# One counter for the exponentials, plain products in unit 14, results by ScalarE and a new order of the work

## The diff under test

Four things. All exponentials count up one semaphore instead of one per score bank, so that VectorE's reciprocal waits once instead of four times; the mask product and the seeding of the scores wait for the last reciprocal alone. Unit 14 (B6) takes plain fp32 products for the output projection, the convolution and pooling; its low parts fall away. The last results of units 13, 14 and of the first graph of 15 are made by ScalarE in two steps (subtract the centre, multiply by the root) instead of by VectorE in one, and for these VectorE makes the centre with the sign turned. And the order of the work on all four engines is new: below, the step and the end of TensorE, and the ends of ScalarE and VectorE; starts and steps of the others change in the same manner.

```diff
-PLAIN = 15
+PLAIN = 14
+BY_ACT = ((13, 0), (14, 0), (15, 0))
 LAST_LAG = 6
...
         max_ready = [sem(f"max_ready{g}") for g in range(GROUPS)]
-        exp_done = [sem(f"exp_done{g}") for g in range(GROUPS)]
+        exp_done = sem("exp_done")
         seeded = [sem(f"seeded{g}") for g in range(GROUPS)]
         inv_ready = [sem(f"inv_ready{b}") for b in range(NB)]
...
+        def result_done(p, part=0):
+            u = unit_of["B", p]
+            at = BY_ACT.index((u, part)) if (u, part) in BY_ACT else None
+            if at is not None:
+                return result_by_act, at + 1
+            ahead = [x for x in BY_ACT if x < (u, part)]
+            return normed["D"], p + 1 + part - len(ahead)
...
                 else:
-                    for b in IN_PSUM:
-                        pe.wait_ge(inv_ready[b], u)
+                    pe.wait_ge(inv_ready[NB - 1], u)
                 for g in range(GROUPS):
                     if u > 0 and g in SEEDED:
                         continue
-                    if u > 0:
-                        pe.wait_ge(exp_done[g], NB * u)
                     mm(scores[g][:], ident_bf[:], mask[units[u][0]][:].rearrange("p a b -> p (a b)"),
...
             def step(u):
-                if is_unit(u - 2, "A"): output(u - 2)
-                if is_unit(u, "A"): project(u, 1, "k")
+                if is_unit(u, "B"): project_v(u)
+                if is_unit(u, "B"): score_mask(u)
+                if is_unit(u - 5, "B"): pool_product(u - 5)
+                if is_unit(u + 1, "B"): transpose_input(u + 1)
                 if is_unit(u - 1, "B"): probs_transpose(u - 1, 1)
-                if is_unit(u, "B"): project(u, 0, "q")
-                if is_unit(u, "B"): project(u, 1, "k")
-                if is_unit(u - 2, "B"): output(u - 2)
-                if is_unit(u + 1, "B"): transpose_input(u + 1)
-                if is_unit(u - 5, "B"): pool_product(u - 5)
-                if is_unit(u, "B"): project_v(u)
+                if is_unit(u - 1, "A"): probs_transpose(u - 1, 0)
+                if is_unit(u - 1, "A"): probs_transpose(u - 1, 2)
                 if is_unit(u - 1, "A"): probs_transpose(u - 1, 1)
+                if is_unit(u, "B"): score(u, 0)
                 if is_unit(u, "A"): score_mask(u)
-                if is_unit(u - 1, "A"): probs_transpose(u - 1, 0)
-                if is_unit(u, "B"): score_mask(u)
-                if is_unit(u, "B"): score(u, 0)
                 if is_unit(u, "B"): score(u, 1)
                 if is_unit(u - 1, "B"): probs_transpose(u - 1, 0)
+                if is_unit(u, "A"): score(u, 0)
                 if is_unit(u, "B"): score(u, 2)
                 if is_unit(u, "B"): score(u, 3)
-                if is_unit(u - 1, "A"): probs_transpose(u - 1, 2)
-                if is_unit(u, "A"): score(u, 0)
+                if is_unit(u - 1, "A"): probs_transpose(u - 1, 3)
                 if is_unit(u, "A"): score(u, 1)
                 if is_unit(u, "A"): score(u, 2)
-                if is_unit(u - 1, "A"): probs_transpose(u - 1, 3)
                 if is_unit(u, "A"): score(u, 3)
+                if is_unit(u - 1, "A"): values(u - 1)
+                if is_unit(u - 1, "B"): probs_transpose(u - 1, 2)
+                if is_unit(u - 2, "B"): mix(u - 2)
                 if is_unit(u - 1, "B"): probs_transpose(u - 1, 3)
-                if is_unit(u - 1, "A"): values(u - 1)
-                if is_unit(u - 2, "B"): mix(u - 2)
-                if is_unit(u - 1, "B"): probs_transpose(u - 1, 2)
+                if is_unit(u, "A"): project_v(u)
                 if is_unit(u - 3, "B"): convolve(u - 3)
-                if is_unit(u, "A"): project_v(u)
+                if is_unit(u + 1, "A"): project(u + 1, 0, "q")
                 if is_unit(u - 1, "B"): values(u - 1)
-                if is_unit(u + 1, "A"): project(u + 1, 0, "q")
+                if is_unit(u - 1, "A"): output(u - 1)
+                if is_unit(u + 1, "B"): project(u + 1, 0, "q")
+                if is_unit(u + 1, "B"): project(u + 1, 1, "k")
+                if is_unit(u - 1, "B"): output(u - 1)
+                if is_unit(u + 1, "A"): project(u + 1, 1, "k")
             for u in steps:
...
             probs_transpose(last_unit - 1, 3)
             values(last_unit - 1)
+            pool_product(last_unit - 4)
             mix(last_unit - 2)
-            pool_product(last_unit - 4)
             output(last_unit - 1)
+            project_v(last_unit)
+            probs_transpose(last_unit, 0)
             convolve(last_unit - 2)
-            probs_transpose(last_unit, 0)
-            project_v(last_unit)
             probs_transpose(last_unit, 1)
             mix(last_unit - 1)
             values(last_unit)
             output(last_unit)
             probs_transpose(last_unit, 3)
             probs_transpose(last_unit, 2)
-            keep_warm(1)
             convolve(last_unit - 1)
             values(last_unit, 1)
+            pool_product(last_unit - 2)
+            output(last_unit, 1)
+            mix(last_unit)
+            convolve(last_unit)
             keep_warm(1)
-            output(last_unit, 1)
-            pool_product(last_unit - 2)
+            mix(last_unit, 1)
+            pool_product(last_unit - 1)
+            convolve(last_unit, 1)
+            keep_warm(1)
+            pool_product(last_unit)
             keep_warm(2)
-            mix(last_unit)
             keep_warm(2)
-            convolve(last_unit)
+            pool_product(last_unit, 1)
             keep_warm(2)
-            pool_product(last_unit - 1)
-            mix(last_unit, 1)
-            convolve(last_unit, 1)
-            pool_product(last_unit)
             keep_warm(5)
             keep_warm(1)
-            pool_product(last_unit, 1)
...
+                last.then_inc(exp_done, 1)
             def seed_scores(u, g):
                 if u == 0:
                     return
-                act.wait_ge(exp_done[g], NB * u)
-                for b in IN_PSUM:
-                    act.wait_ge(inv_ready[b], u)
+                act.wait_ge(inv_ready[NB - 1], u)
                 nc.scalar.copy(scores[g][:], mask[units[u][0]][:].rearrange("p a b -> p (a b)")).then_inc(seeded[g], 1)
...
+            def result_by_scalar(u, part=0):
+                p, turn = units[u][1], BY_ACT.index((u, part)) + 1
+                act.wait_ge(centre_ready, p + 1 + part)
+                act.wait_ge(rstd_ready["D"], p + 1 + part)
+                if p >= 2 and part == 0:
+                    act.wait_ge(result_stored[p % 2], 16 * (p // 2))
+                for b in graphs(u, part):
+                    last = nc.scalar.activation(result[p % 2][:, b, :], x_in("D", p)[:, b, :], ACT.Identity,
+                                                bias=centre_D[p % 2][:, b:b + 1])
+                last.then_inc(centred_D_ready, 1)
+                act.wait_ge(centred_D_ready, turn)
+                for b in graphs(u, part):
+                    last = nc.scalar.activation(result[p % 2][:, b, :], result[p % 2][:, b, :], ACT.Identity,
+                                                scale=rstd("D", p)[:, b:b + 1])
+                last.then_inc(result_by_act, 1)
...
+            heads_hi(last_unit)
             mix_hi(last_unit - 1)
-            heads_hi(last_unit)
+            save_probs(last_unit, 3)
             save_probs(last_unit, 2)
             save_pool_hi(last_unit - 2)
-            save_probs(last_unit, 3)
             heads_hi(last_unit, 1)
+            pool_rectify(last_unit - 2)
             mix_hi(last_unit)
-            save_pool_hi(last_unit - 1)
-            pool_rectify(last_unit - 2)
+            result_by_scalar(last_unit - 2)
             mix_hi(last_unit, 1)
             pool_rectify(last_unit - 1)
+            result_by_scalar(last_unit - 1)
             pool_rectify(last_unit)
+            result_by_scalar(last_unit)
             pool_rectify(last_unit, 1)
...
             def invert(u, b):
-                for g in range(GROUPS):
-                    dve.wait_ge(exp_done[g], NB * u + b + 1)
+                dve.wait_ge(exp_done, (NB * u + b + 1) * GROUPS)
                 nc.vector.reciprocal(inv_denom[u % 2][:, b, :].rearrange("p (c g) -> p c g", c=FC), sums_of(u, b)
                                      ).then_inc(inv_ready[b], 1)
...
-                    dve.wait_ge(normed["D"], p - 1)
+                    dve.wait_ge(*result_done(p - 2))
+                if (u, part) in BY_ACT:
+                    of = span(u, part)
+                    stt(out=minus_sum[:, of], in0=mean_var("D", p)[:, of, 0], scalar=-1.0, in1=pool_relu[:, of],
+                        op0=ALU.mult, op1=ALU.subtract).then_inc(minus_sum_ready, 1)
+                    dve.wait_ge(minus_sum_ready, BY_ACT.index((u, part)) + 1)
+                    tt(centre_D[p % 2][:, of], minus_sum[:, of], pool_relu[:, of], ALU.add).then_inc(centre_ready, 1)
+                    return
...
             def normalise_d(u, part=0):
```

(120 more changed lines are left out.)

231 lines of the change are left out of this document (102 added, 129 removed).

## The computation

```python
# x: (128 graphs, 128 nodes, 256), adj: (128, 128), shared
x = layernorm(x + L0(x, adj))    # o = attention(x) @ w_proj + b; L0 = o + layernorm(o) * gamma + beta
x = layernorm(x + L1(x, adj))    # attention with biases; scores + (1 - adj) * -1e9
x = layernorm(x + L2(x, adj))    # (D^-1/2 adj D^-1/2) @ (x @ W) + bias
x = layernorm(x + L3(x))         # A = adj @ x, C = adj @ x + b
#   L3: out[n] = max over m of relu(A[m] + C[n] - A[n]), which is relu(max(A) + b)

def attention(x):                # 8 heads of 32 columns
    s = q @ k.T / sqrt(32); s = where(adj == 0, -inf, s)
    return softmax(s) @ v
```

## Baseline

| what | value |
|---|---|
| time, median of 3 | 225.35 us (225.27 to 246.7) |
| profiled execution, time | 226.39 us |
| its span, slowest core | 224.6 us (cores 222.3 to 224.6) |
| TensorE (PE) busy | 213.3 us, 95% |
| ScalarE (ACT) busy | 193.5 us, 86% |
| VectorE (DVE) busy | 182.1 us, 81% |
| GpSimd (POOL) busy | 146.7 us, 65% |
| chain that ended last | PE 38%, ACT 19%, POOL 18%, DVE 13%, issue 9% |

### Its profile

How to read it: one execution, slowest core, us unless ns; L and a number is a source line. 1 busy time by engine, 2 the same in 40 slices (tenths; PEclk the granted TensorE clock), 3 DMA queues, 4 the chain that set the end, 5 groups by cost and what they waited for, 6 DMA issues and landing times.

```text
span 224.6 us, 6580 instructions; the slowest of 8 cores (222.3 to 224.6 us)
## 1 busy us (share of the span) xinstructions
PE 213.3 (95%) x2327; PEld 184.3 (82%) x2327; DVE 182.1 (81%) x501; ACT 193.5 (86%) x739; POOL 146.7 (65%) x162
## 2 busy tenths in 40 slices
PE   7979999899999999999999999999999999999981
PEld 2768798788798989988997899898998979788740
DVE  1440797798988768887999798998899999899995
ACT  4568999999999999999899999999998989995311
POOL 3155467686846693779578775889474937768761
PEclk9996999999999999999999999999999999999997
DMA  6994020023000300022000100010000100001112
GB/s 148 289 291 151 1 96 1 3 50 96 3 0 3 93 3 3 3 47 50 0 3 4 48 3 0 3 48 3 0 4 0 50 1 3 0 4 48 49 48 93
DMA packets 5072, 9.80 MB, mean 44 GB/s; under 512 B 560, under 2 KB 944, under 8 KB 5040
## 3 DMA queue, kind: packets, MB, share of 16 engines
q1 hardware_dynamic: 5040, 9.38, 14.0%
HBM read 7.28 MB, written 2.10 MB: 42 GB/s over the span
## 4 chain that ended last, share of the span: by engine, by line
PE 38%; ACT 19%; POOL 18%; DVE 13%; issue 9%; DVEq 0%; POOLq 0%; ACTq 0%
ACT probs L822 11%; PE ring L400 9%; POOL probs L1465 8%; PE ring L456 6%; PE ring L416 5%; PE ring L481 5%; PE scores L446 4%; PE ring L469 3%; ACT pT L838 3%; PE scores L334 2%; POOL resid_C L1434 2%; POOL pool_lo L1471 2%; PE scores L432 2%; POOL resid_B L1434 2%; DVE stats_C L1136 1%
## 5 line engine op out<-in xcount | busy, mean ns | idle before, releaser
L1465 POOL TENSOR_TENSOR probs<-probs,inv_denom 128x512 f32<-128x512 f32 x64 | 67.2, 1064 | 39.6 <-DVE inv_denom L1102 39.6
L822 ACT ACTIVATE probs<-scores,neg_max 128x128 f32<-128x128 f32 x256 | 87.6, 472 | 3.2 <-DVE neg_max L1096 2.2
L822 ACT ACTIVATION_READ_ACCUMULATOR probs<-scores,neg_max 128x1 f32 x256 | 67.2, 282 | 0.0
L1096 DVE TENSOR_REDUCE neg_max<-scores 128x4 f32<-128x512 f32 x64 | 40.2, 682 | 3.5 <-PE scores L446 3.3
L838 ACT COPY pT<-ring 128x512 f32<-128x512 f32 x64 | 37.8, 651 | 5.0 <-PE ring L456 5.0
L456 PE MATMUL ring<-ident,probs 128*128 128x128 f32 x256 | 36.5, 278 | 1.9 <-POOL probs L1465 1.9
L456 PEld LDWEIGHTS ring<-ident,probs 128*128 128x128 f32 x256 | 28.8, 141 | 6.3 <-issue 2.8
L446 PEld LDWEIGHTS scores<-kT,qT 32*128 32x128 f32 x512 | 17.2, 186 | 4.5 <-issue 4.0
L446 PE MATMUL scores<-kT,qT 32*128 32x128 f32 x512 | 20.3, 283 | 0.0
L469 PE MATMUL ring<-pT,v 128*32 128x128 f32 x512 | 18.7, 277 | 0.0
L1102 DVE RECIPROCAL inv_denom<-scores 128x8 f32<-128x8 f32 x32 | 6.6, 206 | 14.8 <-ACT probs L822 14.3
(11 more groups left out here) (159 smaller groups left out, 593.4 us busy)
## 6 DMA issues: line engine op xcount, KB each, us to landing
x_turned<-in_x_turned SPq DMA_DIRECT2D x8, 256.0 KB, 3.5
x_in_A<-in_x SPq DMA_DIRECT2D x8, 256.0 KB, 3.3
out<-result SPq DMA_DIRECT2D x7, 256.0 KB, 2.0
stage_A<-in_w_A SPq DMA_DIRECT2D x4, 256.0 KB, 5.1
stage_B<-in_w_B SPq DMA_DIRECT2D x2, 512.0 KB, 8.3
later_rows<-in_later_rows SPq DMA_DIRECT2D x1, 388.0 KB, 10.0
first_rows<-in_first_rows SPq DMA_DIRECT2D x1, 256.0 KB, 6.4
stage_conv<-in_w_conv SPq DMA_DIRECT2D x1, 256.0 KB, 11.0
```

The source lines that it names most:

```text
L822: last = nc.scalar.activation(probs[s][:, b, h, :], scores[g][:, slot * P:(slot + 1) * P], ACT.Exp, bias=neg_max[s][:, g, slot:slot + 1], ...
L1096: nc.vector.tensor_reduce(neg_max[u % 2][:, g, :], scores[g][:].rearrange("p (n k) -> p n k", k=P), AX_X, ALU.max, negate=True).then_inc(m ...
L1465: tt(probs_, probs_, by, ALU.mult).then_inc(probs_ready[b * FC + c], 1)
```

## On the chip

Change in run time: -1.3%.

The kernel after takes 222.56 us (222.25 to 222.85, 4 runs), before 225.87 us in the same comparison (225.35 in the three runs named above). Some executions run in a slower state, as one of 246.7 us did among the four that give 225.87 us; all ratios leave these out. The ratio is 0.9867, 95% interval 0.984 to 0.9894: 2.4 to 3.6 us faster. The forecast was 222.0 us, range 218.8 to 225.6. The profiled execution took 222.66 us; its spans are 220.0 to 220.9 us, before 222.3 to 224.6.

A forecast was written before the change was run, and what follows sets the result against it. The prediction took TensorE to bound most of the kernel, with VectorE in the chain that ends last. From 225.35 us it took 2.45 us for the tail and 0.9 us for counter and order: 222.0 us, range 218.8 to 225.6 us.

The forecast's parts named there:

- Where the kernel is bound: Middle and end: TensorE without idle time from 140 to 180 us; from 212 us the chain ending last runs through VectorE.
- TensorE gains nothing by plain products: Unit 14 on TensorE: split product of two graphs about 2.5 us busy, plain about 2.1 us, so hardly shorter.
- The results by ScalarE: Tail: results leaving VectorE save 0.7 us at 215.72 us and about 0.55 us of delay before the last centre.
- The plain products' own share: Tail, unit 14: the second VectorE subtraction and GpSimd's pool_lo fall away, counted as 0.6 us each.
- Counter and order: Whole kernel: single counter and new order together estimated at 0.9 us; the reciprocals' 14.8 us of idling stays.
- The other side: 13 middle and late units: exponentials or transposes wait for GpSimd's scaling, 0.4 us each, giving back 5.2 us, ending at 227.2 us.

The follow-up runs named there:

- three parts in the old order: Kernel before with one exponential counter, unit 14 in plain products and results of units 13, 14 and first graph of 15 by ScalarE, order otherwise old: 227.4 us, ratio 1.009.

## Review

### Why the forecast of 222.0 us held, and which of its terms did not

The change makes the kernel 2.4 to 3.6 us faster (225.87 to 222.56 us, ratio 0.9867). The main cause lies at the end of the program, here the time from the last row maximum of unit 15 to the end of the span, a mean over cores: with the results of units 13, 14 and the first of 15 given back to VectorE, the end took 29.13 us, as in the kernel before (29.11), against 27.72 with them on ScalarE. Those are 1.4 of the 2.35 us by which the mean core got shorter (without the one core of before that had lost its clock). The other 0.98 us lie ahead of the end: 0.36 from the new start, measured with only the order up to the values of unit 0 changed (unit 15 done at 193.28 us instead of 193.64), and 0.77 in the middle from unit 2 to unit 15, of which 0.29 came with the counter in the old order. The two add up to 0.15 us too much, within the spread of the cores.

**Where the kernel is bound.** The forecast said that the middle is TensorE's and only the last stretch VectorE's. That held: both kernels have TensorE busy for 39.9 to 40.0 of 40 us from 140 to 180 us, and the middle gave 0.77 us in 157. At the end VectorE was busy for 9.46 of the last 12.6 us on core 3, and work taken from it there shortened the program.

**TensorE gains nothing by plain products.** Forecast was about 2.1 us for a plain product of two graphs in place of 2.5 us busy. The trace after has 2.0 us for it, and the middle was as long with unit 14 in split products (156.14 us) as with plain ones (156.19).

**The results by ScalarE: 0.7 + 0.55 = 1.25 us.** The forecast took the pair of results ahead of the input of the last normalisation as 0.7 us, and the three ahead of the last centre as 0.55 us of delay. This step held in mechanism and nearly in size. The end got 1.41 us longer with the results back on VectorE. On core 0, counted from the last row maximum, the pair cost 0.79 us and the three another 0.37; the last 0.2 us lie behind the last result, where the forecast had nothing. ScalarE's two steps of 0.91 us are slower than VectorE's 0.73 and cost nothing that the trace shows, as ScalarE had the time: even with them it was busy for 6.50 of the last 12.6 us.

**The plain products' own share: 0.6 + 0.6 us.** The forecast counted 0.6 us for a subtraction that VectorE no longer makes and 0.6 us for pool_lo, the low part of the pooling input, which GpSimd no longer makes. This term was mis-sized. With plain products, the counter and the new order, but the results on VectorE, the end was 29.13 us against 29.11: on balance they gave the end nothing. The step assumed that work taken off VectorE and GpSimd counts singly. It doesn't: with split products in the new order the end was 3.5 us longer (2.9 us on the cores that kept their clock), because the pool product waits for pool_lo in front of the last convolution. The plain product pays for the place in which the order puts it. What it would be worth in the old order by itself was not measured.

**Counter and order: 0.9 us, an estimate.** Up to unit 15 it measured 0.98 us, 0.36 of which came from the start, which the forecast didn't look at. The forecast also took the 14.8 us for which VectorE idles ahead of its reciprocals as given; they fell to 10.5, mostly with the new order.

**How the sum came out near.** The forecast's sum was 3.35 us, the mean core got 2.35 us shorter, and the excess is the 1.2 us of the plain products less 0.2 us in the other terms. That the time came out at 222.56 us, so near to 222.0, was in part luck: against the 1.2 us that were not there stood 0.4 to 1.0 us by which the time, that of the slowest core, fell more than the mean core, and the forecast had no term for that.

**The start, which the forecast had left out.** Before, TensorE waited up to 1.93 us in one piece ahead of the first transpose of the probabilities, and a core could lose its clock there: 0.66 granted from 16 to 20 us (down to the lower level, 0.50) on core 7, which came 1.5 us later to unit 1 than the mean of the others, while the time is that of the slowest core. After, the wait is in two pieces, of 0.64 and 0.99 us on core 7 and of 0.65 and 1.09 at most on the others, and all 8 cores have 1.00. With the value product of unit 0 put back in the kernel after, the second wait was 2.4 us in one piece (the first stayed at 0.64), four of eight cores fell to the lower clock in the profile and at least one did in each of 10 executions, and the time was 225.13 us, the whole gain lost. Of these 2.6 us, 0.9 reached even three cores that kept their clock; core 6, which lost it, was another 2.0 us late. In the kernel before the loss was rarer, 5 of 38 executions, and the new start alone gave 0.5 us (ratio 0.9976, 0.9959 to 0.9993) and not the 1.5 of that one trace. The Trainium skill (TensorE: Matmul & The Clock Gate, Part 1: The HAM clock gate) says that the monitor behind the clock runs freely and doesn't start with the kernel. The traces agree in so far as the same wait of 2.4 us took the clock of core 6 and not of core 7.

**The other side.** The forecast's way to 227.2 us was new waits for GpSimd's scaling in the middle; they did not come, the middle got shorter. The real risk was elsewhere: the three parts in the old order took 227.4 us, since VectorE waited 1.48 us for a buffer from which ScalarE still made results, and TensorE 2.23 us behind it.

What stays open: the mean core got 2.35 us shorter and the time 2.7 to 3.3 us, by which median of the kernel before one takes (225.27 to 225.87). The difference goes to the slowest core, and how much of it is the clock at the start is not shown: the new start alone gave 0.5 us (interval 0.2 to 0.9), of which 0.36 reached the mean core without any loss of the clock.

### What to carry to other kernels

Work can be moved to a slower engine that has time: 1.82 us on ScalarE instead of 0.73 on VectorE, and 1.4 us of the program less. But ask first what holds its inputs: the same move at another place in the old order held a buffer, and the end came out 2.2 us longer, about 0.4 of it from a lower clock behind the wait. And where a kernel runs on several cores, look for TensorE's longest wait on each core and not only on the slowest: one wait of 2.4 us in place of 1.0 took back the whole gain of a change.

### What the runs showed of the hardware

Waits of TensorE of less than 2 us went with a fall to the lower clock on single cores: 1.93 us on core 7 of the kernel before (granted 0.66 from 16 to 20 us), 1.28 us behind one of 0.48 on core 1 of the kernel before with the value product of unit 0 moved ahead of the first transpose (0.52 from 20 to 22 us), and 0.85 us behind one of 0.53 on five of eight cores with unit 14 in split products (0.60 from 214 to 218 us on core 6). The length of a wait did not decide it alone. With the three parts in the old order, 1.98 and 1.97 us left cores 2 and 4 at 1.00, and 2.4 us took the clock of four cores of eight when the value product was put back in the kernel after. Waits of 0.64 or 0.65 and 0.97 to 1.09 us, about 5 us apart at the start, took it on none of 32 cores: those of the kernel after, of the new start alone, and of the kernel after with results by VectorE or unit 14 split.

The lower clock costs where TensorE is at work again: with unit 14 in split products a convolution of four matmul records took 1.91 us on core 6, where four such records take 1.03 at the full clock.
